# One step less between a tile's attention read and its feed-forward

**Trace summary.** The page is one execution under the profiler, slowest core; times in us unless marked ns, Lnnn a source line. Parts: engine busy times, 40 slices in busy tenths (PEclk is TensorE's granted clock), DMA queues, the critical chain, the costliest instruction groups (busy, mean ns, idle before and its releaser), DMA issues.

```text
span 328.7 us, 5851 instructions; the slowest of 8 cores (326.2 to 328.7 us)
## 1 busy us (share of the span) xinstructions
PE 301.7 (92%) x2020; PEld 150.2 (46%) x2053; DVE 157.2 (48%) x373; ACT 150.8 (46%) x327; POOL 18.7 (6%) x35
## 2 busy tenths in 40 slices
PE   3679999999999999999999999999999988999950
PEld 0224444444456474445444455445455444555420
DVE  1243334440011013346575775674664667666774
ACT  3366000000521333456657757756746766666650
POOL 0006960000000000000000000000000000000000
PEclk9979999999999999999999999999999999999975
DMA  7999999999500960000001131231132131111104
GB/s 166 324 341 246 159 164 164 162 155 168 76 2 27 271 216 2 0 2 1 0 2 67 63 129 66 64 128 68 64 131 102 47 108 65 67 63 67 48 30 180
DMA packets 16254, 34.54 MB, mean 105 GB/s; under 512 B 2465, under 2 KB 4641, under 8 KB 16226
## 3 DMA queue, kind: packets, MB, share of 16 engines
q1 hardware_dynamic: 10016, 25.44, 23.7%
q0 software_dynamic: 6208, 8.73, 18.0%
q10 hardware_dynamic: 2, 0.00, 0.0%
HBM read 34.50 MB, written 8.39 MB: 130 GB/s over the span
## 4 chain that ended last, share of the span: by engine, by line
PE 81%; DVE 7%; issue 4%; DMA 3%; SPq 3%; ACT 1%; DVEq 1%; ACTq 0%
PE ps L236 16%; PE ps L529 16%; PE ps L573 15%; PE ps L545 12%; PE ps L283 8%; PE ps L353 4%; DMA P_sb<-xt 3%; PE ps L603 2%; PE ps L593 2%; DVE xs_sb L722 1%; SPq L471 1%; PE ps L366 1%; SPq L473 1%; DVE HT_sb L751 1%; PE ps L557 1%
## 5 line engine op out<-in xcount | busy, mean ns | idle before, releaser
L236 PE MATMUL ps<-wv_sb,xT_sb 128*128 128x512 bf16 x251 | 60.2, 399 | 6.8 <-DVE xT_sb L385 4.9
L573 PE MATMUL ps<-V_sb,P_sb 128*128 128x512 bf16 x262 | 62.0, 380 | 0.9 <-issue 0.5
L529 PE MATMUL ps<-xT_sb,Kp_sb 128*128 128x512 bf16 (+3 forms) x312 | 60.6, 347 | 0.5 <-issue 0.2
L236 PEld LDWEIGHTS ps<-wv_sb,xT_sb 128*128 128x128 bf16 x256 | 25.4, 101 | 42.0 <-issue 15.2
L545 PE MATMUL ps<-xT_sb,B_sb 128*128 128x512 bf16 x188 | 43.2, 379 | 0.6 <-DVE xs_sb L722 0.3
L912 ACT ACTIVATE HT_sb<-ps,b1x_sb,w1c_sb 128x128 bf16<-128x128 f32 x80 | 29.6, 459 | 28.3 <-PE ps L587 28.3
L529 PEld LDWEIGHTS ps<-xT_sb,Kp_sb 128*128 128x128 bf16 x320 | 29.2, 98 | 27.1
L573 PEld LDWEIGHTS ps<-V_sb,P_sb 128*128 128x128 bf16 x272 | 25.6, 98 | 29.4
L462 ACT ACTIVATE B_sb<-ps 128x1024 bf16<-128x1024 f32 x8 | 7.9, 1026 | 62.7 <-PE ps L283 62.7
L391 DVE TENSOR_TENSOR V_sb<-ps,bvb_sb 128x512 bf16<-128x512 f32 x32 | 20.2, 684 | 33.0 <-PE ps L236 32.9
L865 ACT ACTIVATE P_sb<-ps,eb_sb 128x1024 bf16<-128x1024 f32 (+7 forms) x24 | 20.7, 862 | 19.1 <-DVE eb_sb L688 19.0
(11 more groups left out here) (108 smaller groups left out, 244.1 us busy)
## 6 DMA issues: line engine op xcount, KB each, us to landing
xs_sb<-x SPq DMA_DIRECT2D x16, 512.0 KB, 4.8
z<-xs_sb SPq DMA_DIRECT2D x15, 512.0 KB, 2.8
Kp_sb<-wv SPq DMA_DIRECT2D x16, 256.0 KB, 8.5
P_sb<-xt SPq DMA_DIRECT2D x16, 256.0 KB, 9.3
xT_sb<-xt POOLq DMA_DIRECT2D x8, 256.0 KB, 11.0
wkT_sb<-wkT POOLq DMA_DIRECT2D x8, 256.0 KB, 23.9
wqT_sb<-wqT POOLq DMA_DIRECT2D x8, 256.0 KB, 24.6
P_sb<-wvT POOLq DMA_DIRECT2D x1, 2048.0 KB, 44.5
```

The source lines that it names most:

```text
L236: return t.matmul(ps[:, k * 1024 + vt * 512:k * 1024 + vt * 512 + 512], xT[:, kc * T + tt * 128:kc * T + tt * 128 + 128], wv[:, kc * D + v ...
L529: ins = t.matmul(ps[:, BASE[k] + s0:BASE[k] + s0 + sw], Kp[:, kc * T + jc * 128:kc * T + jc * 128 + 128], xT[:, kc * T + i0 + s0:kc * T + ...
L573: ins = t.matmul(ps[:, k * 1024 + vt * 512:k * 1024 + vt * 512 + 512], P[:, o:o + 128], V[:, jc * VS + vt * 512:jc * VS + vt * 512 + 512], ...
```

**Timings so far.**

| what | before |
|---|---|
| time, median of 3 runs | 330.52 us |
| profiled execution: its time, its span | 330.26 us, 328.7 us |
| TensorE (PE) busy | 301.7 us, 92% |
| VectorE (DVE) busy | 157.2 us, 48% |
| ScalarE (ACT) busy | 150.8 us, 46% |
| chain of waits that ended last | PE 81%, DVE 7%, issue 4%, DMA 3% |
| mean granted TensorE clock, cores 0 to 3, 4 to 7 | 0.978, 0.982 |

**Computes.**

```python
queries, keys, values = x @ Wq + bq, x @ Wk + bk, x @ Wv + bv
logits = einsum('bik,bjk->bij', queries, keys)          # j > i set to -inf
probs  = softmax(logits, axis=1) / sqrt(1024)
x = layernorm(x + (x + einsum('bij,bjv->biv', probs, values)))
s = einsum('btd,dm->btm', x, Win) + bin_
h = relu(s[..., None] * W1 + b1)                        # M x INNER
g = einsum('btmh,mh->btm', h, W2) + b2
x = layernorm(x + einsum('btm,md->btd', g, Wout) + bout)
```

**Patch.** From step 2 to step 11, tile s-2 is now transposed and finished in the same step s, one step after its read. In steps 2 to 7 its transposition stands behind the scores, in steps 8 to 10 between the two halves of the K' unit, in step 11 behind that unit. `ffn_g` follows both halves of the read, `ffn_o` the forming of the next feed-forward input. VectorE and ScalarE follow in the same order: VectorE does `resid`, `zpre` and `sev` ahead of the maxima, and `vrelu` behind them; ScalarE does both normalisations ahead of the first exponential and `relu` behind it. The PSUM slots are counted anew, the output of tile 9 among them.

```diff
-        if s >= 3:
-            slot["o", s - 3] = n % 3
+        if s >= 2:
+            slot["o", s - 2] = n % 3
             n += 1
-    slot["o", 9] = 2
...
-            def kprime(n):
+            def kprime(n, halves):
                 nt, u = n // 4, n % 4
                 k = SLOT["k", n]
-                into(k, (aK, 2 * n + 2))
-                for h in range(2):
+                if halves[0] == 0:
+                    into(k, (aK, 2 * n + 2))
+                for h in halves:
...
-                ins.then_inc(pK, 1)
+                if halves[-1] == 1:
+                    ins.then_inc(pK, 1)
...
             for s in range(LATE):
                 for c in range(NCH[s]):
                     score(s, c)
-                kprime(4 + s)
+                if 2 <= s < 8:
+                    ffn_t(s - 2)
+                kprime(4 + s, (0,))
+                if 8 <= s < LATE - 1:
+                    ffn_t(s - 2)
+                kprime(4 + s, (1,))
                 if s == LATE - 1:
-                    ffn_g(s - 3)
+                    ffn_t(s - 2)
                 if s >= 1:
                     read_v(s - 1, 0, 0, s)
-                if s == LATE - 1:
-                    ffn_o(s - 3)
-                    ffn_t(s - 2)
-                elif s >= 3:
-                    ffn_g(s - 3)
-                if s >= 1:
                     read_v(s - 1, 1, 0, s)
-                if s == LATE - 1:
+                if s >= 2:
                     ffn_g(s - 2)
                 if s >= 1:
                     read_s(s - 1)
-                if s == LATE - 1:
+                if s >= 2:
                     ffn_o(s - 2)
-                else:
-                    if s >= 3:
-                        ffn_o(s - 3)
-                    if s >= 2:
-                        ffn_t(s - 2)
...
@@ VectorE
-                if s >= 3:
-                    vrelu(s - 3)
                 if s >= 2:
                     resid(s - 2)
-                if s >= 4:
-                    zpre(s - 4)
-                smax(s, 0)
+                if s >= 3:
+                    zpre(s - 3)
                 if s >= 2:
                     sev(s - 2)
-                if NCH[s] == 2:
-                    smax(s, 1)
-                if s == LATE - 1:
-                    gev(s - 3)
+                for c in range(NCH[s]):
+                    smax(s, c)
+                if s >= 2:
+                    vrelu(s - 2)
                 if s >= 4:
                     norm2(s - 4)
                 scale(s)
-                if s == LATE - 1:
-                    vrelu(s - 2)
-                    zpre(s - 3)
+                if s >= 2:
                     gev(s - 2)
-                elif s >= 3:
-                    gev(s - 3)
...
@@ ScalarE
-                if s >= 3:
-                    relu(s - 3)
                 if s >= 2:
                     stat1(s - 2)
+                if s >= 3:
+                    stat2(s - 3)
                 sexp(s, 0)
-                if s >= 4:
-                    stat2(s - 4)
+                if s >= 2:
+                    relu(s - 2)
                 if NCH[s] == 2:
                     sexp(s, 1)
                 k_evac(a, 4 + s, SLOT["k", 4 + s])
-                if s == LATE - 1:
-                    relu(s - 2)
-                    stat2(s - 3)
```

**Effect.** The edit cost 0.74% of the run time.

The changed kernel takes 333.45 us (median of 7 runs, 332.82 to 333.89). Against the kernel before, timed on the same chips, the ratio is 1.0074, with a 95% interval of 1.0054 to 1.0094: slower by about 2.4 us. The profiled execution has a span of 332.1 us. Executions that the chip disturbed are left out of the ratio; one of before, 386.91 us, was among them.

The account below looks back on a forecast made before the run. The prediction took TensorE to bound the kernel where the change acts. Waits removed, 0.7 to 1.0 us, less 0.5 us of new waits gave 0.2 to 0.5 us gained: 330.1 us, range 328.5 to 331.9.

Parts of the forecast that it names:

- What the change adds: TensorE waits on a chain through VectorE and ScalarE: 0.1 to 0.3 us in two or three steps, 0.5 us in all.
- The chain through VectorE and ScalarE: Cycle between residual sums, estimated at 12 us in steps 2 and 3, then falling; a TensorE step takes about as long.
- The transposition: On TensorE, must find the first normalisation done: 3.54 us from residual sum to reciprocal root, shorter than the work covering it.
- What the change removes: Step 11's waits for the residual sum: K' gains 0.28 us, 0.7 of 1.14 us remains; with smaller gaps 0.7 to 1.0 gained.
- few tenths of smaller gaps: TensorE gaps in the steps before step 11, counted within the total gain of 0.7 to 1.0 us.
- The other side: VectorE and ScalarE cycle exceeds TensorE's step by 0.25 us in all ten steps: 332.6 us; slower by over 0.5%: chance 0.18.

**Why the prediction was wrong.**

**The main cause.** The kernel became slower because the change put the feed-forward's contraction behind both halves of the read instead of between them. The contraction's result goes to VectorE, is copied there, and comes back to TensorE as the stationary operand of the output projection. That trip takes 0.77 us from the contraction's end to the projection's start (207.60 to 208.37 us in step 6), and behind both halves only 0.51 us of other matmuls covers it, those that form the next feed-forward input (`read_s`). With this order alone put back, the changed kernel took 329.17 us instead of 333.45 us, 0.9962 (0.9945 to 0.9978) of the kernel before. With this order alone put into the kernel before, that took 332.34 us, 1.0068 (1.0052 to 1.0084) of it. So the rest of the change is a gain of about 0.4%, and this one line of order turns it into a loss of 0.7%. Over steps 2 to 11 that is 1.1 us won and 3.4 us lost.

The length of each step, from the start of one mask matmul on the diagonal (one in each step) to that of the next, in us, on the profiled core of each kernel; step 11 includes the first half of step 12's read:

| step | before | after | after, contraction back between the halves |
|---|---|---|---|
| 2 | 10.83 | 12.96 | 12.97 |
| 3 | 11.97 | 12.41 | 11.97 |
| 4 | 12.31 | 12.46 | 11.98 |
| 5 | 12.44 | 12.47 | 12.02 |
| 6 | 12.11 | 12.47 | 12.05 |
| 7 | 12.31 | 12.48 | 12.08 |
| 8 | 12.10 | 12.46 | 12.10 |
| 9 | 12.13 | 12.47 | 12.14 |
| 10 | 12.18 | 12.48 | 12.17 |
| 11 | 17.64 | 15.66 | 15.45 |
| sum | 126.02 | 128.32 | 124.93 |

**What the change adds: the step that failed.** For what the change adds, the prediction's sum had one term: the chain from the residual sum through VectorE and ScalarE to the copy, with 0.5 us of waits in two or three steps. The new place of the contraction in TensorE's own order it put at nothing, without a reason, though the diff shows it. That term measures 3.4 us over steps 3 to 11 (the column "after" less the last column): 0.44 us in step 3, 0.48 us in step 4, then falling to 0.21 us in step 11, as `read_s` grows by one matmul a step and covers more of the trip.

**The chain through VectorE and ScalarE.** The prediction took it to be about as long as TensorE's step in steps 2 and 3, with 0.5 us of waits in all. The place was right and the size too small: step 2 alone waits 0.87 us, for a copy that follows VectorE's scaling of the probabilities with no idle time, and it still waits so with the contraction put back. With the copy moved ahead of the scaling in that step alone, the wait fell to 0.31 us, but step 3's rose from 0.28 to 0.58 us, and only 0.24 us was won. From step 3 to step 11 of the changed kernel this chain has slack: VectorE stood idle for 0.43 to 4.24 us ahead of the copy, until the contraction was done. With the contraction put back that slack is gone in steps 3 to 7, where the copy follows the scaling without idle time, but TensorE did not wait for it.

**The transposition.** That it finds the first normalisation done in every step was right: between 140 and 276 us no wait of TensorE for it is listed.

**What the change removes.** Right, and undersized. In step 11 of the kernel before, the K' unit waited 0.28 us and the projection 1.14 us, both for the residual sum. The first wait is gone, and of the second 0.43 us stayed, ahead of step 12's read, where 0.7 us was forecast. The "few tenths of smaller gaps" that the prediction expected to win in earlier steps were 1.04 us in steps 4 to 7 (the column "before" less the last column: 0.33, 0.42, 0.06, 0.23), and the prediction did not say what they were. Those of steps 4 to 6 are the copy again. In the kernel before, VectorE copied straight after the scaling with no idle time, and the projection started 0.25 to 0.26 us after the copy's end. VectorE and TensorE in step 5 (L557 and L561 form the next feed-forward input):

```profile
190.22 0.49 DVE L709 TENSOR_SCALAR P_sb<-P_sb,R_sb 128x1024 bf16<-128x1024 bf16 x1
...
190.41 0.40 PE L557 MATMUL ps<-winc_sb,xT_sb 128*128 128x64 bf16 x8
...
190.62 0.34 DVE L742 TENSOR_SCALAR gTs_sb<-ps,b2x_sb 64x128 bf16<-64x128 f32 x1
...
190.65 0.31 PE L561 MATMUL ps<-V_sb,P_sb 128*128 128x64 bf16 x5
...
191.22 0.59 PE L603 MATMUL ps<-wout_sb,gTs_sb 65*128 65x512 bf16 x2 [0.26 <-DVE gTs_sb L742]
```

So by the trace VectorE held TensorE in steps 4 to 6 of the kernel before, and the change relieved that. With step 11, which the reordering alone left as it was (0.21 us), this is also why that reordering cost the kernel before 2.3 us and not 3.4 us. The 0.23 us of step 7 lie between the scores and K'; what held K' there is not shown. In steps 2 and 11 together the rest of the change is worth nothing: step 2 takes on one feed-forward with its wait, +2.14 us, and step 11 gives one up with its two waits, -2.19 us (last column less "before").

**The other side.** As the strongest way to slower the prediction named 332.6 us, by the copy holding the projection a quarter of a microsecond in all ten steps; it gave slower by over 0.5% a chance of 0.18. The time nearly fits and the waits stand where it said, but that is luck: it blamed too long a cycle of VectorE, and the contraction put back removed the waits of steps 3 to 11 with VectorE's work unchanged. The right reason could have been had from the diff and the trace of the kernel before. There the copy takes 0.34 us and the waiting projection starts 0.26 us after the copy's end (190.62 + 0.34 = 190.96, to 191.22). Those 0.60 us, without the way from the contraction to the copy, are already more than the 0.55 us that `read_s` lasts in the same step (190.41 to 190.96).

**What to carry to other kernels.**

When a result goes from TensorE to another engine and back, count the work that TensorE has between handing it out and wanting it again, and set it against the whole trip (here 0.77 us for a copy of 0.35 us), not against the copy or the other engine's load. Moving a matmul group past others leaves the amount of work as it was and changes exactly this cover. Where a change shortens a pipeline by a step, list each hand-over once more in the new order.

**What the runs showed of the hardware.**

A short wait on TensorE cost more than its listed idle time. At the end of step 7 the projection started 0.17 us before its predecessor's modelled end when its operand was ready (the changed kernel with the contraction put back), and 0.23 us after it when it had to wait (the changed kernel): 0.40 us lost, 0.23 us listed. The starts of the matmuls give the same 0.40 us without the modelled ends, and so do the step lengths (12.48 and 12.08 us). The Trainium skill, "TensorE: Matmul & The Clock Gate", section "Part 2: What happens when you issue a matmul", says that the drain of one matmul overlaps the fill of the next, and that an isolated matmul cannot hide its drain. The same section puts the constant part of a single matmul's latency, issue, drain and the rest together, at about 166 ns on a warm clock. The overlap of 0.17 us in this trace, at a granted clock of 1.00, is of that size; that it is the drain is not shown here, because the trace's ends are modelled.

Over steps 3 to 11 the same is seen in sum: putting the contraction back won 3.4 us, while the waits listed for steps 3 to 9 come to 1.76 us (0.28 + 0.32 + 0.29 + 0.26 + 0.23 + 0.21 + 0.17), and those of steps 10 and 11 are too short to be listed.
